# PNA stage of a graph network: a full wait ahead of a single one-hot tile, and an earlier conversion of source numbers

**Profiler page.** How to read it: one execution, slowest core, us unless ns; L and a number is a source line. 1 busy time by engine, 2 the same in 40 slices (tenths; PEclk the granted TensorE clock), 3 DMA queues, 4 the chain that set the end, 5 groups by cost and what they waited for, 6 DMA issues and landing times.

```text
span 8015.2 us, 250768 instructions
## 1 busy us (share of the span) xinstructions
PE 3863.9 (48%) x98225; PEld 3580.7 (45%) x98449; DVE 6019.5 (75%) x21055; ACT 1445.5 (18%) x4313; POOL 5459.1 (68%) x5319
## 2 busy tenths in 40 slices
PE   3777467774767557775677751000010000038874
PEld 3766467773766557775577740000000000026663
DVE  6777688886888868887788866777756777747775
ACT  0101023332333323333233320000000000001110
POOL 4677667772777637776477745777757777737776
PEclk9888788887888878887788875555555555569997
DMA  2222234442444414444244422222222222222232
GB/s 97 78 76 83 62 136 173 170 170 71 161 171 170 174 60 170 170 179 145 87 174 170 170 106 75 72 65 72 68 67 71 72 65 72 70 67 85 85 94 69
DMA packets 291789, 879.45 MB, mean 110 GB/s; under 512 B 116279, under 2 KB 117256, under 8 KB 262072
## 3 DMA queue, kind: packets, MB, share of 16 engines
q1 hardware_dynamic: 90568, 593.17, 19.7%
q0 software_dynamic: 171552, 186.85, 10.4%
q10 hardware_dynamic: 29520, 97.79, 3.4%
HBM read 314.87 MB, written 562.03 MB: 109 GB/s over the span
## 4 chain that ended last, share of the span: by engine, by line
POOL 63%; issue 23%; DVE 6%; PE 4%; DMA 3%; ACT 0%; SPq 0%; DVEq 0%; POOLq 0%; ACTq 0%
POOL gath L525 33%; POOL msgs L525 29%; PE psA L845 1%; POOL nodes L525 1%; DVE msgs L1417 1%; DVE Z L1124 1%; DMA rgat_table<-tab 1%; DVE fa L1176 1%; PE psA L838 1%; DMA runs<-rows 0%; PE psA L681 0%; PE psA L847 0%; DVE Y L1124 0%; DMA rgcn_table<-tab 0%; DVE rows L1217 0%
## 5 line engine op out<-in xcount | busy, mean ns | idle before, releaser
L525 POOL DMA_INDIRECT msgs<-pna_table,srci x2240 | 2474.1, 1105 | 1035.5 <-issue 681.4
L716 PE MATMUL psH<-Z,msgs 128*128 128x64 bf16 x44800 | 2233.6, 199 | 880.0 <-DVE msgs L1206 873.4
L716 PEld LDWEIGHTS psH<-Z,msgs 128*128 128x128 bf16 x44800 | 2180.4, 102 | 71.8 <-issue 22.3
L716 PE MATMUL psH<-QN,msgs 128*128 128x64 bf16 x22400 | 2207.1, 199 | 0.0
L716 PEld LDWEIGHTS psH<-QN,msgs 128*128 128x128 bf16 x22400 | 2083.7, 102 | 0.0
L525 POOL DMA_INDIRECT gath<-rgat_table,reli x1568 | 1498.6, 956 | 498.4 <-issue 498.4
L1206 DVE TENSOR_SCALAR msgs<-gath 128x1024 bf16<-128x1024 bf16 x2800 | 1249.1, 454 | 191.9 <-PE psH L716 161.3
L1561 DVE SCALAR_TENSOR_TENSOR rows<-rows,negs_now,psA 128x128 f32<-128x128 f32 x3136 | 1064.3, 339 | 264.0 <-ACT gath L929 201.9
L1565 DVE SCALAR_TENSOR_TENSOR rows<-rows,cont_now,psA 128x128 f32<-128x128 f32 x3136 | 1064.4, 339 | 0.0
L773 PE MATMUL psA<-ident,before_c 128*68 128x128 f32 (+1 forms) x3 | 1.3, 442 | 2072.4 <-DVEq L1145 2072.4
L773 PEld LDWEIGHTS psA<-ident,before_c 128*68 128x68 f32 (+1 forms) x3 | 0.5, 150 | 2073.0 <-DVEq L1145 2073.0
(11 more groups left out here) (339 smaller groups left out, 8492.0 us busy)
## 6 DMA issues: line engine op xcount, KB each, us to landing
runs<-rows SPq DMA_DIRECT2D x224, 1792.0 KB
gath<-in_pna_near ACTq DMA_DIRECT2D x116, 512.0 KB
runs<-rows SPq DMA_DIRECT2D x56, 1008.0 KB
msgs<-pna_table,srci POOLq DMA_INDIRECT x2240
runs<-rows SPq DMA_DIRECT2D x28, 924.0 KB
qx<-rgat_spread SPq DMA_DIRECT2D x56, 448.0 KB
gath<-rgat_table,reli POOLq DMA_INDIRECT x1568
runs<-rows SPq DMA_DIRECT2D x28, 896.0 KB
```

The lines of the kernel that those rows point to most:

```text
L525: pool.indirect_dma_start(dst, None, table, bass.IndirectOffsetOnAxis(ap=idx, axis=0), **({} if bound is None else dict(bounds_check=bound ...
L716: last = nc.tensor.matmul(psH[:, c * w:(c + 1) * w], hots[s % RING][:, c * P:(c + 1) * P], part[:, s, :], start=False, stop=False)
```

**Starting point.**

| What | Value |
|---|---|
| Median of three runs | 8003.0 us |
| Profiled execution, its own time | 8016.94 us |
| Its span | 8015.2 us |
| VectorE (DVE) busy | 6019.5 us, 75% |
| GpSimd (POOL) busy | 5459.1 us, 68% |
| TensorE (PE) busy | 3863.9 us, 48% |
| ScalarE (ACT) busy | 1445.5 us, 18% |
| Chain that ended last, by engine | POOL 63%, issue 23%, DVE 6%, PE 4%, DMA 3% |
| Chain, share of the PNA gathers (msgs, L525) | 29% |

**Computes.**

```python
def _pna_layer(h, src, dst, WM, bM, WU, bU, g_t, b_t, Wmix, bmix, g_o, b_o):
    n = h.shape[0]
    msg = jnp.concatenate([h[src], h[dst]], axis=1) @ WM + bM
    deg = jax.ops.segment_sum(jnp.ones(src.shape[0], h.dtype), dst, num_segments=n)
    denom = jnp.maximum(deg, 1.0)[:, None]
    s = jax.ops.segment_sum(msg, dst, num_segments=n)
    mean = s / denom
    mean_sq = jax.ops.segment_sum(msg * msg, dst, num_segments=n) / denom
    var = jax.nn.relu(mean_sq - mean * mean)
    std = jnp.sqrt(var + 1e-30)
    has = (deg > 0)[:, None]
    mx = jnp.where(has, jax.ops.segment_max(msg, dst, num_segments=n), 0.0)
    mn = jnp.where(has, jax.ops.segment_min(msg, dst, num_segments=n), 0.0)
    ...
for i in range(4):
    h = _pna_layer(h, src, dst, ...)
```

**Patch.** In a step that exactly one one-hot tile follows, VectorE now waits until its whole chain is complete before it goes on to the tile. These are 15 of the 28 steps of a pair (9 in the first half, 6 in the second), in all pairs but the last of a layer. On ScalarE the conversion of the next pair's source numbers, with the load of the ones after it, moves from behind the first message group of a pair to ahead of it; the first group is the one that waits for the gathered rows of the first half.

```diff
                 def pair_messages(b, more):
-                    first_banks(b, 0)
                     if more:
                         act.wait_ge(onehot_ready, b * T + T)
                         next_near(b + 1, *near_of)
+                    first_banks(b, 0)
                     fill_banks(b, 0, 1)
                     free_rows(b, 0, 1)
                     land_picked(b)
...
                             st.add(V.scalar_tensor_tensor(rv[:, h, j, 2 * F:], before[:, 2 * F:],
                                                           cont_now[:, h * n + j:h * n + j + 1], mv[:, F:], ALU.mult, ALU.add))
-                            for _ in range((2 if j < 5 and not h else 1) if one_hots and s < T else 0):
+                            hots = (2 if j < 5 and not h else 1) if one_hots and s < T else 0
+                            if hots == 1:
+                                st.wait()
+                            for _ in range(hots):
                                 one_hot(ring, near, b + 1, s)
                                 s += 1
```

**Outcome.** New time over old: 1.0213, so slower.

The changed kernel took 8176.62 us (median of 4 runs, 8171.79 to 8181.91) against 8005.93 us before. The ratio is 1.0213, with a 95% interval of 1.0201 to 1.0226: slower by 171 us.

A forecast was written before the change was run, and what follows sets the result against it. VectorE was to bound a PNA pair at 27.8 us, against 28.1 us set by GpSimd's gathers before; 0.3 us times 112 pairs saves 34 us, giving 7970 us, 8 times in 10 between 7890 and 8110 us.

The forecast's parts named there:

- The gathers on GpSimd set the pace, and single one-hot tiles stretch them from 0.94 to 1.39 us: PNA on GpSimd: 20 gathers take 28.1 us a pair, 24.8 us undisturbed; VectorE's tiles cost 3.3 us.
- The full wait gives GpSimd back most of the loss: Single steps in PNA: the wait was to return most of the 3.3 us a pair that gathers lose to tiles.
- a gap in VectorE's stream: Ahead of an awaited tile: a small gap, as in RGCN where gathers stay at 0.94 us, was to free the gathers.
- The wait puts a tile back by 0.12 us, 1.8 us a pair: VectorE's 15 single steps: tile starts after the sum step's 0.34 us and a 0.04 us gap, instead of 0.26 us behind.
- the gap behind a completed step, 0.04 us: VectorE, between a completed sum step and the awaited tile: 0.04 us, added to the step's 0.34 us.
- a rival way at about 8120 us: VectorE held up by gathers, 0.2 us on every second tile, ending near 8120 us; no own chance, slower overall 0.35.
- Without the wait at its start VectorE's pair is 26.0 us: VectorE in PNA: a pair without its 2.1 us start wait for source numbers and first messages takes 26.0 us.
- 27.8 us against the gathers' 28.1 us: PNA pair: VectorE with the new waits bounds it at 27.8 us, against 28.1 us for gathers; 0.3 us gained.
- counted 112 pairs alike: All PNA pairs: 0.3 us saved in each of 112 pairs, 34 us in all.
- The earlier conversion lets VectorE start sooner: Start of a PNA pair: it removes VectorE's start wait; alone it brings nothing while GpSimd sets the pace.
- The strongest way to the slow side, put at 8190 us: Gathers keep step with VectorE, 1.71 to 1.95 us per two single steps, 1.7 us a pair; slower overall 0.35.

**Why the prediction was wrong.**

The forecast was 7970 us, and the kernel took 8176.62 us against 8005.93 us before. In PNA a pair of edge blocks takes VectorE 28 steps, each a maximum step and a sum step. Behind five of them it makes two one-hot tiles (double steps), behind fifteen one (single steps, the ones with the new wait). The main cause is the full wait on VectorE: with it alone the kernel took 8247.44 us, a ratio of 1.0301, and with the earlier conversion alone 8009.32 us, no difference. The change lengthens each of fifteen single steps of a pair by 0.29 us (13.16 us to 17.54 us in all), about 0.21 us of it the wait itself and 0.09 us tiles held up by gathers, and VectorE becomes the engine that sets the pace. The steps of the prediction, one by one:

- The gathers on GpSimd set the pace, and single one-hot tiles stretch them from 0.94 to 1.39 us: right. Where VectorE does not wait ahead of the tile, the gathers average 1105 ns. The earlier conversion alone changed neither that nor the time (8009.32 us), and VectorE's saved wait for source numbers came back as a wait for message rows.

- The full wait gives GpSimd back most of the loss: right in size, wrong in its reason. The gathers fell from 1105 to 988 ns in the mean, so that 20 of them with 0.30 us each take 25.8 us. I ascribed it to a gap in VectorE's stream. But with a wait for the maximum step only, which opens no gap (the tile still starts 0.26 us behind the sum step), the gathers fell to 1019 ns and the kernel took 7847.78 us. With the same instruction asking for something already met, they stayed at 1101 ns and the kernel took 8015.88 us. Among the gathers that lie wholly in the nine single steps of the first half, the mean was 1.26 us with the wait already met, 1.04 us with the wait for the maximum step, and 0.95 us with the full wait alone. So what counts is how early the tile is let go behind the steps ahead of it. Why it counts is inferred. The Trainium skill, page "SBUF — State Buffer", section "Who interferes with whom", says that VectorE in a 2-port mode and GpSimd exclude each other and that whoever issues first holds the shared ports for its whole instruction. By that rule a tile issued later leaves the turn to GpSimd more often, and the three runs agree, with 1101, 1019 and 1008 ns over all gathers as the tile is held back longer. They show the order of the three, not the ports.

- The wait puts a tile back by 0.12 us, 1.8 us a pair: this is the step that failed. It priced the wait too low and left out what the freed gathers take from VectorE. The tile starts 0.46 us behind the start of the sum step in place of 0.26 us, so 0.20 us later. I took the gap behind a completed step, 0.04 us, from two small steps of another stage; here it is 0.12 us (the sum step of 2515.66 ends at 2516.00, the tile starts at 2516.12). With half of the gathers taken away, with the whole change and with neither part of it, nine awaited steps still cost 1.87 us more than nine plain ones, 0.21 us each. So 15 steps cost about 3.1 us a pair, not 1.8 us. The page "VectorE: DVE Perf Modes" of the Trainium skill, section "The DRAIN you can't avoid", reports a chain of copies in which a semaphore after each costs nothing extra. In this loop it is not free: before the change the next instruction started 0.26 us into a sum step of 0.34 us, and the full wait gives up that overlap besides the gap. The measurement decides.

- Left out of the sum, and named only as a rival way at about 8120 us: gathers now hold up tiles. A single tile lasted 0.51 us in the mean, against 0.43 us before. That is 0.09 us over 15 tiles, 1.3 us a pair. With half the gathers the tiles fell to 0.45 us and the kernel to 8091.39 us. The contention was not removed; it moved from the engine that had set the pace to the one that now does.

- Without the wait at its start VectorE's pair is 26.0 us: near only because two misses nearly cancel. All idle time between pairs taken off gives 25.90 us (27.93 less 2.03). But 1.12 us of it stays in every kernel in which VectorE set the pace, also with half the gathers and neither part of the change. And the double steps do not keep their 8.60 us. After the change they take 6.93 us: VectorE waits less for TensorE there (161.3 us before, 92.4 us after), and a tile in them lasts 0.44 us in place of 0.50 us. With half the gathers and neither part of the change the whole pair took 25.51 us.

- The corrected sum, an account after the fact, since its terms were measured in the runs: 25.90 us, with 1.12 us of idle time, 3.1 us of awaited steps and 1.3 us of held tiles, less 1.66 us in the double steps, comes to 29.8 us; measured 29.72 us. The forecast had set 27.8 us against the gathers' 28.1 us. It also counted 112 pairs alike, but the last pair of each layer has no new waits and shrank from 22.5 to 15.1 us.

- The earlier conversion lets VectorE start sooner: its use was real, but only with the wait. It took the kernel from 8247.44 us to 8176.62 us, and the tiles' wait for TensorE from 164.1 us to 92.4 us. The gain sits in the double steps (7.57 to 6.93 us) and not in the idle time between pairs, which is 1.12 us in both. TensorE starts on the new tiles sooner: in the mean over the pairs 0.60 us behind VectorE's first step, and 0.85 us without the earlier conversion. In both kernels the profile puts its wait down to ScalarE (L1010), which frees the bank of the picked rows; without the move the conversion stands just ahead of that work. Whether this is the whole gain was not tried by itself.

- The strongest way to the slow side, put at 8190 us, came close in time by a mechanism that did not occur: it had the gathers keep in step with VectorE and grow to 1.65 us, and they shrank. The other way named, tiles held up by 0.2 us every second time (8120 us), did occur, at 0.09 us a tile.

**What to carry to other kernels.**

Where two engines hold each other up, relief for one is a charge on the other: before adding a wait, sum both engines' time per turn of the loop with the charge included, since the slower of the two sums is the new pace. Wait for no more than brings the relief: a wait for all but the newest instruction gave 0.9806 where the full wait alone gave 1.0301. Take the price of a wait from awaited steps of the same kind in the same loop, as start-to-start distances, and not from another stage.

**What the runs showed of the hardware that was not expected.**

- Holding a one-hot tile back until the maximum step is complete, while the sum step behind it still runs, does not move the tile's start (0.26 us behind the start of the sum step in both cases). Yet the gathers on GpSimd shorten from 1105 to 1019 ns in the mean.

- Between two pairs VectorE stands idle for about 1.1 us even when nothing it needs is missing. After the change the profile names ScalarE's message group (L984), but in the pair below that group had ended at 2502.22 and VectorE's last step at 2502.51, and the next step began at 2503.59. The first timeline is ScalarE's, the second VectorE's, both of the kernel after:

```profile
2501.75 0.47 ACT L984 ACTIVATE psA<-msgs 128x384 f32<-128x384 f32 x1
```

```profile
2502.18 0.33 DVE L1565 SCALAR_TENSOR_TENSOR rows<-rows,cont_now,psA 128x128 f32<-128x128 f32 x1
2503.59 0.35 DVE L1561 SCALAR_TENSOR_TENSOR rows<-rows,negs_now,psA 128x128 f32<-128x128 f32 x1 [1.08 <-ACT psA L984]
```

The trace also records the instructions of VectorE's queue that the views leave out. In 104 of the 108 gaps after the change there are eight of them between two steps that lie 1.06 us apart: semaphore, register and branch instructions, 0.07 to 0.14 us from start to start, but 0.29 us behind the loop's branch. At the border between the halves of a pair, where there are four and no branch, the idle time was 0.17 us in the kernel before. In the kernel before, the same eight stand there, and what was longer, 0.92 us in the mean, lies at one of them, the wait for the source numbers. No run took the loop apart.
